# Composed weight stored by ScalarE, first transposes a quad apart, and another order of sums and scalings around the composition and the up product

## The chip, the cores and the metric

The kernel runs on the 8 cores of one Trainium2 chip. Each core works on one of eight sequences by itself and with the same program; nothing passes between cores. The time is that of the slowest core, in microseconds (us) on the device. On each core TensorE (PE) multiplies, VectorE (DVE) and ScalarE (ACT) work elementwise, GpSimd (POOL) does small sums and gathers, and SyncE (SP) issues most transfers. Each engine and each queue runs its instructions in the order in which they are written, and waits on semaphores for the others.

## The reference

```python
x = x + _layernorm(_L0_attn_ref(_layernorm(x), ...))     # first layer
x = x + _layernorm(_L0_ffn_ref(_layernorm(x), ...))      # second layer
# end of _L0_attn_ref (x: 4096 rows of 1024 per core)
h2 = _layernorm(x, ln2_g, ln2_b)
m = h2 @ W1 + b1                                         # 1024 -> 3072
m = jnp.square(jnp.where(m > 0, m, 0.01 * m))
x = x + m @ W2 + b2                                      # 3072 -> 1024
# _L0_ffn_ref
W1 = _compose_weight(fc1_logits, fc1_A, fc1_B)           # 1024 x 4096
W2 = _compose_weight(fc2_logits, fc2_A, fc2_B)           # 4096 x 1024
h = jax.nn.gelu(x @ W1)
return h @ W2
# _compose_weight: top 32 of 256 primitives, each of rank 64
w = jax.nn.softmax(vals)
return jnp.einsum('k,kir,kro->io', w, A[idx], B[idx])
```

The matrix products are done on bf16 tiles with sums in f32.

## The kernel before

The rows of a core form 32 blocks of 128 (NT = 32). The program has four stretches. In the first, to about 600 us, each block is normed, projected and carried through the gated attention, and weight W1 of the second layer is composed between (`compose`, stored to `w1c_scr` by ScalarE). In the second, to about 1349 us, the first layer's feed-forward part runs in 8 groups of 4 blocks: `up(g)`, 24 banks of eight 512-wide matmuls, then `down(u)` for its 4 blocks, 48 matmuls each, into psA or psB by turns.

Behind each `down(u)` a chain passes through the engines: `residual(u)` on VectorE adds the bias-corrected residual rows `xr` and takes statistics; POOL makes the reciprocal deviation (`rstd1` on `mvb`); ScalarE norms (`norm_y`); `stream(u)` on VectorE adds the rows of x and takes statistics; POOL again (`mvc`); ScalarE writes the normed bf16 rows (`norm_x1`); SyncE stores both (`store_x1`). POOL also adds the bias b2 to the loaded rows (`add_b2(u)`), in program order with its other work.

The third stretch composes W2 in 16 quads (`prod1` to `prod7`, quad q is one of 16 column pairs). A 2 x 2 block product is made with 7 products in place of 8 (Strassen's scheme in Winograd's form), so each quad needs sums of its operands ahead (`sum_b2` once: tb1, tb2, the difference in place of b12, tb4; `sum_a2(q, 0)` and `sum_a2(q, 1)` per quad into tiles sa) and sums of its results behind (`add_u`, `add_w`, `add_22`, `add_21`, `add_12` on VectorE, `copy_r` and `copy_11` on ScalarE). The A operand of a quad comes by two gathers of POOL (`gather_a2(q)`, three buffers blkb), issued when prod4 of two quads earlier is done. The B operand comes by 8 gathers (`gather_b2`, tiles stgb) that ScalarE scales (`scale_b2`, counted by `s_r2`). The four results of a quad lie in `wst2[q % 2]` and are stored to `w2c_scr` by `store_w2(q)` on SyncE. `copy_11(q)` and `add_22(q)` write that tile again and wait for the store of quad q-2 to land (`s_w2s`).

In the same SyncE queue stand, between the stores: `store_x1(31)`, the loads of the composed W1 (`load_w1(k, h)`, 1 MB each, k = 0 to 3), and `load_xT(G)`, four transposing transfers that bring 1024 normed rows as columns into `xraw`. Of each W1 part `sum_w1(k, 0..3)`, and of each group of rows `sum_x(G, 0..3)`, make the operand sums on VectorE.

The fourth stretch is the second layer: 4 groups G of 16 up quads (`quad1` to `quad7`, seven products of 4 matmuls, n = 16 G + i, J = 16 + n), whose gelus on ScalarE go to `g_scr` by `store_g`; then 16 pairs b of down products (`pair1` to `pair7`, 16 matmuls each, J = 80 + b) on `gT` (`load_g`) and the composed W2 (`load_w2(k)`, sums by `sum_w2(k, 0..3)`, counted by `s_ws2`; operand sums of gT by `sum_g(b, 0..3)`). `copy_r(80)` on ScalarE comes behind `gelu_rest(63)` and waits for the last up product.

The order on TensorE is written out. In the composition it is, for each q:

```python
prod1(q)
prod6(q)
prod4(q - 1)
prod5(q)
prod3(q - 1)
prod2(q)
prod7(q)
```

and the same with quads. `prod2` needs `copy_r` of its quad, `prod7` needs `add_u`, `prod4` needs `add_w`, `prod3` needs `add_22`, `prod6` needs the second sum of sa and, from two quads earlier, `add_21`. Semaphores `s_p1` to `s_p7` count the products; `s_p4.at(q)` is reached when prod4(q-1) is done.

## Time and profile before

| | |
|---|---|
| runs of the kernel | 2393.75, 2396.15, 2771.68 us (median 2396.15) |
| profiled execution | 2403.45 us; span of its slowest core (core 1) 2401.9 us |
| spans of the cores | 2352.0 to 2401.9 us |
| busy on core 1 | PE 2173.4 us (90%), DVE 1415.3 (59%), ACT 808.3 (34%), POOL 369.2 (15%) |
| HBM | 151 GB/s over the span |

The page gives busy time per engine, the span in 40 slices, the DMA queues, and the chain of work that ended last. In its slices TensorE is at nine tenths or more in nearly all, with dips at the start, near 600 to 720 us, near 1320 to 1380 us and at 1500 to 1560 us; the granted clock dips in the same slices. Times in the timeline and the chain are us from the span's start. In a timeline line the bracket holds the idle time of the engine ahead of the instruction and what ended it. In the timeline a group of 8 matmuls shows 1.89 us where the chain, which counts only what it adds, shows 1.73.

### The profile page before, as it was taken

How to read it: one execution, taken by the hardware profiler on the slowest of the kernel's cores; microseconds unless marked ns; L12 is line 12 of the kernel's file. 1: busy time of each engine (PE TensorE's matmuls, PEld its weight loads, DVE VectorE, ACT ScalarE, POOL GpSimd, SP SyncE). 2: the span in 40 equal slices, each digit the busy share in tenths (PEclk: the TensorE clock that was granted, in tenths of full speed). 3: DMA queues.
4: the chain of work that ended last, by engine and by line, in shares of the span. 5: the costliest groups of instructions: out<-in, count | busy, mean ns of one | idle time of the engine just before them, and what ended most of it. 6: DMA issues, size and time to landing. Idle time of an engine off the chain costs nothing.

```text
span 2401.9 us, 32177 instructions; the slowest of 8 cores (2352.0 to 2401.9 us)
## 1 busy us (share of the span) xinstructions
PE 2173.4 (90%) x10180; PEld 984.3 (41%) x10180; DVE 1415.3 (59%) x2207; ACT 808.3 (34%) x1091; POOL 369.2 (15%) x444
## 2 busy tenths in 40 slices
PE   2589999998579999999999799399999999999997
PEld 1234444443234444444444344134444444444443
DVE  5656666654365666567566655156665666555554
ACT  3453333322342454344345310014444442111111
POOL 1222111200113223223322311000000000000000
PEclk9789999999789999999999999699999999999999
DMA  7785555546973434434344679954545365444543
GB/s 187 183 208 131 124 130 136 119 96 170 249 160 123 130 112 138 139 103 135 123 110 158 163 148 199 88 143 112 127 119 123 86 187 180 162 184 163 183 164 123
DMA packets 238583, 349.32 MB, mean 145 GB/s; under 512 B 109521, under 2 KB 175057, under 8 KB 231761
## 3 DMA queue, kind: packets, MB, share of 16 engines
q1 hardware_dynamic: 219122, 282.24, 40.4%
q0 software_dynamic: 14688, 56.63, 13.7%
q10 hardware_dynamic: 4608, 8.39, 1.0%
q8 instruction: 86, 1.41, 0.2%
q14 instruction: 79, 0.65, 0.1%
HBM read 252.85 MB, written 109.05 MB: 151 GB/s over the span
## 4 chain that ended last, share of the span: by engine, by line
PE 82%; DMA 8%; SPq 4%; DVE 3%; issue 2%; ACT 1%; POOL 1%; DVEq 0%; ACTq 0%; POOLq 0%
PE psC L867 8%; PE psD L745 8%; PE psA L867 7%; PE psC L826 7%; PE psA L841 6%; PE psB L841 6%; PE psC L994 6%; PE psA L994 6%; PE psB L670 5%; PE psA L670 4%; PE psD L826 3%; PE psE L826 3%; PE psE L867 3%; PE psD L867 3%; SPq L448 3%; PE psE L994 2%
## 5 line engine op out<-in xcount | busy, mean ns | idle before, releaser
L745 PE MATMUL psD<-blk,resw 128*128 128x512 bf16 x880 | 213.5, 399 | 0.8 <-ACT wst L1670 0.8
L537 POOL TENSOR_TENSOR mva<-mva,powc 128x1 f32<-128x1 f32 x64 | 46.5, 727 | 1024.4 <-DVE mva L1102 1024.4
L826 PE MATMUL psC<-h2T,w1a_b 128*128 128x512 bf16 x768 | 175.4, 382 | 3.7 <-DMA h2T<-h2row 3.7
L1393 DVE SCALAR_TENSOR_TENSOR prel<-prel 128x512 f32<-128x512 f32 x192 | 133.9, 715 | 65.9 <-ACT prel L1772 65.7
L841 PE MATMUL psA<-w2a_b,mT 128*128 128x512 bf16 x768 | 168.8, 379 | 1.3 <-ACT mT L1777 0.7
L841 PE MATMUL psB<-w2a_b,mT 128*128 128x512 bf16 x768 | 168.4, 379 | 0.0
L745 PEld LDWEIGHTS psD<-blk,resw 128*128 128x128 bf16 x880 | 90.1, 103 | 114.2 <-issue 20.7
L670 PE MATMUL psB<-wo_b,hT 128*128 128x512 bf16 x512 | 120.3, 389 | 17.3 <-ACT wo_b L1635 16.5
L670 PE MATMUL psA<-wv_b,hT 128*128 128x512 bf16 x512 | 122.3, 394 | 9.4 <-ACT wv_b L1635 9.4
L1839 ACT ACTIVATE pb<-pb,mva 128x1024 f32<-128x1024 f32 x32 | 39.7, 1241 | 253.0 <-POOL mva L539 253.0
L826 PEld LDWEIGHTS psC<-h2T,w1a_b 128*128 128x128 bf16 x768 | 75.5, 98 | 95.5 <-issue 7.5
L841 PEld LDWEIGHTS psA<-w2a_b,mT 128*128 128x128 bf16 x768 | 74.9, 98 | 92.6 <-issue 2.7
L841 PEld LDWEIGHTS psB<-w2a_b,mT 128*128 128x128 bf16 x768 | 75.1, 98 | 90.6
L867 PE MATMUL psA<-xraw,w1p 128*128 128x512 bf16 x384 | 95.6, 384 | 12.8 <-DVE cu L1416 12.8
L1166 DVE TENSOR_TENSOR ob<-psB,bop 128x1024 f32<-128x1024 f32 x32 | 39.2, 1224 | 112.7 <-PE psB L670 112.5
L531 POOL TENSOR_TENSOR mv<-mv,powc 128x2 f32<-128x2 f32 x32 | 48.7, 1521 | 336.3 <-DVE mv L1097 334.2
L826 PE MATMUL psD<-h2T,w1a_b 128*128 128x512 bf16 x384 | 90.7, 379 | 4.9 <-ACT prel L1772 4.9
L867 PE MATMUL psC<-xraw,w1p 128*128 128x512 bf16 x384 | 94.2, 382 | 0.0
L826 PE MATMUL psE<-h2T,w1a_b 128*128 128x512 bf16 x384 | 90.7, 379 | 0.0
L1728 ACT ACTIVATE yb<-yb,mvb 128x1024 f32<-128x1024 f32 x32 | 39.7, 1240 | 146.6 <-POOL mvb L539 146.6
L1777 ACT ACTIVATE mT<-prel 128x512 bf16<-128x512 f32 x96 | 60.2, 627 | 85.6 <-DVE prel L1393 85.5
L994 PE MATMUL psC<-w2g,gT 128*128 128x512 bf16 x384 | 86.2, 381 | 0.0
(277 smaller groups left out, 3862.3 us busy)
## 6 DMA issues: line engine op xcount, KB each, us to landing
g_scr<-gst SPq DMA_DIRECT2D x64, 512.0 KB, 3.8
gT<-g_scr SPq DMA_DIRECT2D x16, 2048.0 KB, 7.6
xs<-x SPq DMA_DIRECT2D x32, 512.0 KB, 4.2
xb_scr<-xs SPq DMA_DIRECT2D x32, 512.0 KB, 3.3
xa<-xb_scr SPq DMA_DIRECT2D x32, 512.0 KB, 3.9
xr<-xb_scr SPq DMA_DIRECT2D x32, 512.0 KB
xo<-x SPq DMA_DIRECT2D x32, 512.0 KB, 4.2
x_scr<-x SPq DMA_DIRECT2D x32, 512.0 KB, 5.0
```

Source lines behind the costliest of these rows:

```text
L448: e.dma_start_transpose(xraw[G % 2][h].rearrange("p (c t) -> p c t", c=8)[:, :, j * 256:(j + 1) * 256], xn_d[o:o + 256, :]).then_inc(s_xnT ...
L531: e.tensor_tensor(m[:, 4:6], m[:, 2:4], powc, op=ALU.pow).then_inc(*po.up())
L537: e.tensor_tensor(m[:, 3:4], m[:, 2:3], powc[:, 0:1], op=ALU.pow).then_inc(*po.up())
L670: mm = e.matmul(ps[:, n * 512:(n + 1) * 512], hT[t % 6][:, c * 128:(c + 1) * 128], w[:, c * 1024 + n * 512:c * 1024 + (n + 1) * 512], star ...
L745: mm = e.matmul(cbank(j), resw[:, (i // 4) * 8192 + q * 512 + (i % 4) * 128:(i // 4) * 8192 + q * 512 + (i % 4 + 1) * 128], blk[n % 2][:, ...
L826: mm = e.matmul(fcb[j % 4], w1a_b[:, c * HA + fb * 128:c * HA + (fb + 1) * 128], h2T[g % 2][:, c * 512:(c + 1) * 512], start=(c == 0), sto ...
L841: mm = e.matmul(psAB[u % 2][:, n * 512:(n + 1) * 512], mT[:, fb * 512 + i * 128:fb * 512 + (i + 1) * 128], w2a_b[:, fb * 1024 + n * 512:fb ...
L867: mm = e.matmul(bank[:, 0:n], lhs(i), rhs[:, i * n:(i + 1) * n], start=(first and i == 0), stop=(i == k - 1), skip_group_check=not first)
L994: mm = e.matmul(bank, lhs(i), rhs(i), start=(first and i == 0), stop=(i == 15), skip_group_check=not first)
L1393: v.scalar_tensor_tensor(pr, pr, 0.01, pr, op0=ALU.mult, op1=ALU.max).then_inc(s_lk, 1)
L1728: a.activation(yb[u % 2], yb[u % 2], AF.Identity, bias=m[:, 4:5], scale=m[:, 3:4]).then_inc(s_yn, 1)
L1777: a.activation(mT[:, (fb - 1) * 512:fb * 512], prel[(i - 1) % 4], AF.Square).then_inc(s_sqa, 1)
```

## The change

- `store_w2` moves from SyncE to ScalarE: the store of quad q-1 stands behind `copy_11(q)`, that of quad 15 behind the first `gelu_11`.
- SyncE, freed of the stores, issues `load_xT(0, n)`, n = 0 to 3, one at each of `s_p4.at(4)` to `at(7)` (before: all four behind the store of quad 8), and the first four `load_w1` at `s_p4.at(8)` to `at(11)` (before: behind the stores of quads 4 to 7).
- `sum_w1(0, ..)` and `sum_w1(1, ..)` move from quads 7 to 14, one each, to quads 11 to 14, two each; `sum_x(0, ..)` from quads 14 and 15 to 13 and 14. `sum_w1(2, ..)` and `(3, ..)` move from up quads 0 to 7 to 3 to 10.
- ScalarE scales six of the eight B parts ahead of `norm_y(28)` and the last two behind `norm_x1(28)` (before: 3, 2 and 3). `sum_b2` is cut into four steps: tb1 and tb2 behind `residual(29)` (before: behind `residual(30)`), the difference behind the group loop, tb4 behind `sum_a2(0, 0)` (before: behind quad 0).
- Block 30: `norm_y(30)` stands ahead of the composition on ScalarE, `stream(30)` behind the sums of quad 0, `norm_x1(30)` in quad 1. Block 31: b2 is added by VectorE in quad 1, ahead of `residual(31)`; before, POOL added it and `residual(31)` stood in quad 0. `norm_y(31)` moves from quad 1 to 2. `stream(31)` stays in quad 3. POOL's `rstd1` calls follow.
- At the down seam `sum_w2(2, 2)` and `(2, 3)` move behind `add_12(79)`, `sum_g(0, 1)` ahead of `sum_w2(3, 1)`; TensorE's first pair runs pair1(0), quad4, quad3, pair2(0), pair6(0), pair5(0), pair7(0), pair1(1), pair4(0), pair3(0) (before: pair1(0), quad4, quad3, pair6, pair2, pair7, pair5, pair4, pair3, then pair1(1)).

```diff
@@ -441,17 +441,11 @@
 
-            def load_xT(G):
-                for h in range(2):
-                    for j in range(2):
-                        o = G * 1024 + h * 512 + j * 256
-                        e.dma_start_transpose(xraw[G % 2][h].rearrange("p (c t) -> p c t", c=8)[:, :, j * 256:(j + 1) * 256],
-                                              xn_d[o:o + 256, :]).then_inc(s_xnT, 16)
-
-            def store_w2(q):
-                e.wait_ge(*s_c11.at(q + 1))
-                e.wait_ge(*s_c12.at(q + 1))
-                e.dma_start(w2c_d[:, q * 2048:(q + 1) * 2048], wst2[q % 2]).then_inc(s_w2s[q % 2], 16)
+            def load_xT(G, n):
+                h, j = n // 2, n % 2
+                o = G * 1024 + n * 256
+                e.dma_start_transpose(xraw[G % 2][h].rearrange("p (c t) -> p c t", c=8)[:, :, j * 256:(j + 1) * 256],
+                                      xn_d[o:o + 256, :]).then_inc(s_xnT, 16)
 
@@ -477,30 +471,31 @@
 
-            for q in range(16):
-                store_w2(q)
-                if q == 3:
-                    store_x1(NT - 1)
-                    for p in range(2):
-                        e.wait_ge(s_x1s[p], 16 * 16)
-                        e.wait_ge(s_xns[p], 16 * 16)
-                if 4 <= q < 8:
-                    load_w1((q - 4) // 2, q % 2)
-                if q == 8:
-                    load_xT(0)
+            store_x1(NT - 1)
+            for p in range(2):
+                e.wait_ge(s_x1s[p], 16 * 16)
+                e.wait_ge(s_xns[p], 16 * 16)
+            for q in range(4, 8):
+                e.wait_ge(*s_p4.at(q))
+                load_xT(0, q - 4)
+            for q in range(8, 12):
+                e.wait_ge(*s_p4.at(q))
+                load_w1((q - 8) // 2, q % 2)
             e.wait_ge(*s_p3.at(16))
...
                 load_w1(3, h)
-            load_xT(1)
+            for j in range(4):
+                load_xT(1, j)
             for n in range(64):
...
                     e.wait_ge(*s_p4.at(quad(G, 0)))
-                    load_xT(G + 1)
+                    for j in range(4):
+                        load_xT(G + 1, j)
                 if n == 20:
@@ -644,18 +639,21 @@
                         rstd1(mv3[u % 2], s_var3, u + 1, s_rs3)
-                        rstd1(mv4[u % 2], s_var4, u + 1, s_rs4)
                         if u + 2 < NT:
+                            rstd1(mv4[u % 2], s_var4, u + 1, s_rs4)
+                        if u + 3 < NT:
                             add_b2(u + 2)
...
             gather_a2(2)
-            rstd1(mv3[1], s_var3, NT, s_rs3)
+            rstd1(mv4[0], s_var4, NT - 1, s_rs4)
             for q in range(3, 16):
...
                 gather_a2(q)
+                if q == 3:
+                    rstd1(mv3[1], s_var3, NT, s_rs3)
                 if q == 5:
@@ -1017,7 +1015,7 @@
                 if b == 0:
-                    e.wait_ge(*s_ws2.at(14))
+                    e.wait_ge(*s_ws2.at(12))
                 e.wait_ge(*s_sg.at(4 * b + 2))
@@ -1068,14 +1066,21 @@
             for b in range(16):
-                pair1(b)
+                if b != 1:
+                    pair1(b)
                 if b == 0:
...
                     quad3(3, 15)
-                pair6(b)
-                pair2(b)
-                pair7(b)
-                pair5(b)
+                    pair2(0)
+                    pair6(0)
+                    pair5(0)
+                    pair7(0)
+                    pair1(1)
+                else:
+                    pair6(b)
+                    pair2(b)
+                    pair7(b)
+                    pair5(b)
                 pair4(b)
@@ -1351,11 +1356,13 @@
                 if i == 0:
+                    v.wait_ge(s_r2, 6)
+                    v.tensor_tensor(tb1, b12, b11, op=ALU.subtract).then_inc(*s_tb.up())
+                elif i == 1:
                     v.wait_ge(s_r2, 8)
-                    v.tensor_tensor(tb1, b12, b11, op=ALU.subtract).then_inc(*s_tb.up())
                     v.wait_ge(*s_tb.at(1))
                     v.tensor_tensor(tb2, b22, tb1, op=ALU.subtract).then_inc(*s_tb.up())
-                elif i == 1:
+                elif i == 2:
                     v.tensor_tensor(b12, b22, b12, op=ALU.subtract).then_inc(*s_tb.up())
@@ -1399,13 +1406,15 @@
                         residual(4 * g + i)
-                    if 4 * g + i == NT - 2:
+                    if 4 * g + i == NT - 3:
                         sum_b2(0)
-                    if i < 3:
+                        sum_b2(1)
+                    if 4 * g + i < NT - 2 and i < 3:
                         stream(4 * g + i)
+            sum_b2(2)
             v.wait_ge(s_f2, NT)
             sum_a2(0, 0)
-            sum_b2(1)
+            sum_b2(3)
 
@@ -1458,7 +1467,7 @@
                 t1, t2, t4 = (t.rearrange("p (q m) -> p q m", q=4) for t in w2t[k])
-                n = 4 * k
+                n = 4 * k + (0 if k < 3 else -2)
                 if i == 0:
@@ -1542,9 +1551,6 @@
                     sum_a2(0, 1)
-                if q == 15:
-                    sum_x(0, 2)
-                    sum_x(0, 3)
                 if q + 1 < 16:
@@ -1552,15 +1558,21 @@
                 if q == 0:
-                    sum_b2(2)
+                    stream(NT - 2)
+                if q == 1:
+                    v.wait_ge(s_xr[1], 256)
+                    v.tensor_tensor(xr[1], xr[1], b2bc, op=ALU.add).then_inc(s_xrb, 1)
                     residual(NT - 1)
...
                     stream(NT - 1)
-                if 7 <= q < 15:
-                    sum_w1((q - 7) // 4, (q - 7) % 4)
-                if q == 14:
-                    sum_x(0, 0)
-                    sum_x(0, 1)
+                if q in (11, 12):
+                    sum_w1(0, 2 * q - 22)
+                    sum_w1(0, 2 * q - 21)
+                if q in (13, 14):
+                    sum_w1(1, 2 * q - 26)
+                    sum_w1(1, 2 * q - 25)
+                    sum_x(0, 2 * q - 26)
+                    sum_x(0, 2 * q - 25)
 
@@ -1578,10 +1590,12 @@
                     sum_w2(3, 0)
+                    sum_g(0, 1)
                     sum_w2(3, 1)
-                    sum_g(0, 1)
-                if n < 8:
-                    sum_w1(2 + n // 4, n % 4)
+                if 3 <= n < 7:
+                    sum_w1(2, n - 3)
+                if 7 <= n < 11:
+                    sum_w1(3, n - 7)
                 if G < 3 and i in (13, 14):
@@ -1589,10 +1603,12 @@
                 if G == 3 and i == 14:
-                    for m in range(4):
-                        sum_w2(2, m)
+                    sum_w2(2, 0)
+                    sum_w2(2, 1)
             add_21(79)
             add_12(79)
+            sum_w2(2, 2)
+            sum_w2(2, 3)
             for b in range(16):
@@ -1777,15 +1793,16 @@
                     a.wait_ge(s_f1, 24 * NG)
-                    for q in range(3):
+                    for q in range(6):
                         scale_b2(q)
...
                     if i < 3:
-                        norm_y(u)
-                        norm_x1(u)
+                        if u < NT - 2:
+                            norm_y(u)
+                            norm_x1(u)
                     if g == NG - 1:
-                        for q in ((3, 4), (5, 6, 7), (), ())[i]:
+                        for q in ((6, 7), (), (), ())[i]:
                             scale_b2(q)
@@ -1804,15 +1821,25 @@
 
+            def store_w2(q):
+                a.wait_ge(*s_c11.at(q + 1))
+                a.wait_ge(*s_c12.at(q + 1))
+                a.dma_start(w2c_d[:, q * 2048:(q + 1) * 2048], wst2[q % 2]).then_inc(s_w2s[q % 2], 16)
+
+            norm_y(NT - 2)
             for q in range(16):
...
                 if q == 1:
+                    norm_x1(NT - 2)
+                if q == 2:
                     norm_y(NT - 1)
...
                     norm_x1(NT - 1)
+                if q >= 1:
+                    store_w2(q - 1)
 
@@ -1843,6 +1870,8 @@
                 gelu_11(n)
+                if n == 0:
+                    store_w2(15)
             gelu_rest(63)
...
```

## Rows read from the trace of the kernel before

**Rows 1.** The list of cores: span and mean granted TensorE clock

```profile
core 1: 2401.9 us, clock 0.958
...
core 3: 2352.0 us, clock 0.967
```

**Rows 2.** Who waited for whom, core 1, TensorE: us in total, times, longest

```profile
PE psE L867 <- DVE wstb L1431: 37.6, 1, 37.6
...
PE psA L867 <- DVE cu L1416: 12.8, 4, 5.8
...
PE psC L867 <- DVE tb L1362: 1.8, 1, 1.8
```

**Rows 3.** The same list for core 5

```profile
PE psE L867 <- DVE wstb L1431: 32.4, 1, 32.4
```

**Rows 4.** Chain that ended last, core 1, in order: start us, us, what

```profile
1480.74 8.15 SPq L448
...
1514.35 30.77 SPq L448
1545.28 5.32 DMA w2c_scr<-wstb
```

**Rows 5.** Timeline, core 1, composition: start, us, engine, line, operation, [idle <-releaser]

```profile
1550.69 0.69 DVE L1431 TENSOR_TENSOR wstb<-cw,psE 128x512 bf16<-128x512 f32 x1 [42.84 <-DMA w2c_scr<-wstb]
...
1551.53 3.24 PE L867 MATMUL psE<-resw,sa 128*128 128x512 bf16 x8 [37.56 <-DVE wstb L1431]
```

**Rows 6.** DMA queues of core 1, 1480 to 1545 us: packets, MB, share

```profile
q0 software_dynamic: 1086, 3.97, 52.6%
```

**Rows 7.** DMA queues and issues of core 0, 1477 to 1500 us

```profile
q0 software_dynamic: 531, 1.91, 50.6%
...
w2c_scr<-wstb SPq DMA_DIRECT2D x2, 512.0 KB, 8.4
```

**Rows 8.** Timeline of SyncE's queue on core 0

```profile
1477.46 22.14 SPq L448 DMA_TRANSPOSE xraw<-xn_scr  x4
```

**Rows 9.** Timeline, core 1, seam from the first layer's down product

```profile
1326.49 1.23 DVE L1347 TENSOR_TENSOR x<-yb,xo 128x1024 f32<-128x1024 f32 x1 [4.72 <-ACT yb L1728]
...
1329.70 1.23 DVE L1337 TENSOR_TENSOR yb<-psB,xr 128x1024 f32<-128x1024 f32 x1
...
1349.72 2.29 DVE L1355 TENSOR_TENSOR tb<-resw 128x4096 bf16<-128x4096 bf16 x1 [5.10 <-ACT resw L1739]
1350.91 3.29 POOL L576 TENSOR_TENSOR xr<-xr,b2bc 128x1024 f32<-128x1024 f32 x1 [8.37 <-DMA xr<-xb_scr]
1352.11 4.24 DVE L1357 TENSOR_TENSOR tb<-resw,tb 128x4096 bf16<-128x4096 bf16 x1
...
1363.68 3.30 PE L867 MATMUL psC<-tb,sa 128*128 128x512 bf16 x8 [12.46 <-DVE sa L1376]
```

**Rows 10.** Timeline, core 1, first up quads

```profile
1611.29 1.23 DVE L1448 TENSOR_TENSOR w1s<-w1p 128x2048 bf16<-128x2048 bf16 x1 [7.45 <-DMA w1p<-w1c_scr]
...
1613.26 1.87 PE L867 MATMUL psA<-xraw,w1p 128*128 128x512 bf16 x4 [5.83 <-DVE cu L1416]
```

**Rows 11.** Chain that ended last, core 1, behind that wait

```profile
1615.12 3.41 PE psC L867 x8
...
1624.95 0.86 PE psC L867 x4
```

**Rows 12.** Timeline, core 1, seam into the second layer's down product

```profile
1992.74 1.23 DVE L1466 TENSOR_TENSOR w2t<-w2g 128x2048 bf16<-128x2048 bf16 x1 [2.62 <-DMA w2g<-w2c_scr]
...
1998.32 1.86 PE L867 MATMUL psA<-xraw,w1p 128*128 128x512 bf16 x4 [4.67 <-DVE cu L1416]
...
2005.88 3.62 PE L994 MATMUL psC<-w2t,sg 128*128 128x512 bf16 x16
```

**Rows 13.** Timeline of ScalarE, core 1, copies of two neighbouring quads

```profile
1408.74 0.60 ACT L1805 ACTIVATE wstb<-psA 128x512 bf16<-128x512 f32 x1 [7.98 <-PE psA L867]
...
1420.83 0.60 ACT L1805 ACTIVATE wstb<-psC 128x512 bf16<-128x512 f32 x1 [7.98 <-PE psC L867]
```

## The prediction

> **What bounds the kernel now.** I read the page first: TensorE is the busiest engine in nearly every slice, so time can come only from its idle stretches and from the matmuls that run at the lower clock after one. The list of cores shows that core 1 sets the time with 2401.9 us while core 3 needs 2352.0 [rows 1]: there is a common path, and something that hits some cores only. The list of who waits for whom gives the idle stretches of TensorE on core 1: 37.6 us once behind VectorE's wstb, 12.8 us in four pieces behind cu, 1.8 us behind tb [rows 2], and 12.46 us once behind sa [rows 9]. The same list for core 5 has the large one too, 32.4 us [rows 3].
>
> Place B, the large wait. In the chain of what ended last, SyncE issues the four transposes of load_xT(0) from 1480.7 to 1545.1, 64 us, the last alone 30.8 [rows 4]. The store of quad 9 stands behind them on SyncE's queue, is issued at 1545.3 and lands 5.3 us later. VectorE waits 42.8 us for that landing, since its sum writes the tile that is stored, and TensorE 37.6 us for VectorE [rows 5].
>
> Place A, the seam into the composition. POOL's add of b2 for row block 31 waits 8.4 us for its transfer and runs to 1354.2 [rows 9]. Behind it on POOL stands the rstd of block 30, behind that norm_y(30) on ScalarE, then stream(30) on VectorE, then sum_a2(0,0), for which TensorE idles. tb1 and tb2 are late as well: tb1 waits 5.1 us for the last scaling, tb2 ends at 1356.4 [rows 9].
>
> Place C, the first up quads. sum_w1(2,0) waits 7.45 us for a load that was issued just before [rows 10]; add_u stands behind it, and TensorE idles 5.83 us before quad 1's quad7 [rows 10]. Place D, the seam into the down product: the four sums of w2 block 2, after 2.6 us for their load, stand ahead of add_u(79), and TensorE idles 4.67 us [rows 12].
>
> **The change part by part.**
>
> 1. Stores on ScalarE, transposes from quad 4 on, a quad apart. Behind a transpose SyncE then holds only loads, and what needs them, sum_w1 and sum_x, is moved later too. B goes: 37.6 us, and the clock, since the 8 matmuls after it took 3.24 us [rows 5] where 8 at full clock take 1.73 (twice 0.86, [rows 11]): 1.5. Sum 39.1 us. ScalarE issues the 16 stores; even if one held it a whole microsecond, it idles 8.0 us before each copy_11 [rows 13]: nothing. The price is a wait. Store q-1 is issued behind copy_11(q), at 1409.4 in the quad of [rows 13], and copy_11(q+1), due at 1420.8, waits for its landing: 11.4 us later. On core 0 two such stores beside transposes and gathers took 8.4 us [rows 7]. Some 7 us more are free: copy_r of the next quad is due two products (3.5 us) later, and its reader prod2 four products after that, with a sum on VectorE between. I take nothing. The transposes still overlap gathers, but one at a time. On core 0 all four were issued in 22 us [rows 8] with no wait like B, and a quad lasts 12.1 us (the distance of the copies, [rows 13]). Nothing here; a gain is excluded, the upper price is rival 1.
>
> 2. Seam A. b2 of block 31 is added on VectorE in quad 1, so POOL no longer holds block 30 up; stream(30) moves behind the sums of quad 0, stream(31) stays in quad 3; scalings 0 to 5 run before norm_y(28), 6 and 7 before norm_y(29); tb1 and tb2 follow residual(29). On VectorE a stream or a residual with its statistics takes 3.2 us (1326.49 to 1329.70, [rows 9]), a sum of tb's shape 2.3. From 1329.7: residual(29) 3.2, tb1 and tb2 4.6, stream(29) 3.2, residual(30) 3.2, the b12 difference 2.3, with 1.5 us of waits for norm_y(29): 1347.7. TensorE reaches prod6(0) at 1363.7 less 12.5, 1351.2, and frees VectorE for the first sa one product earlier, at 1349.5; two sums of 0.7 us [rows 5] end at 1350.9. The wait goes, with the slow clock behind it (3.30 against 1.73) and the 1.8 us for tb4, which now comes ahead of quad 0's sums: 15.8 us. In quads 0 to 2 VectorE has nine sums of 0.69, 6.2 us of 12.1, plus 3.2 for stream(30), or 1.2 + 3.2 for b2 and residual(31): it fits. If the scalings came 10 us late, the term would be 5.
> tb2 took 4.24 us beside POOL's 3.29 us add, tb1, of the same shape, 2.29 [rows 9]; in the new place POOL has gathers or nothing. The Trainium skill (SBUF — State Buffer, section "SBUF: two separate sides") says that VectorE and GpSimd share one port pair as an exclusive lock, the loser blocking for the whole instruction. By it tb2 would take up to 3.3 us more if an add met it again, and the sum be 1 to 2 us smaller; by the row and the new order, nothing.
>
> 3. Place C. w1 blocks 2 and 3 are summed from quads 3 and 7 on and needed in quads 8 and 12. The load is back at 1611.3 [rows 10]; an up quad is seven products of 0.86, 6.0 us, so quad 3 ends near 1622. The 5.83 us go, and the clock: 1.87 + 3.41 us for 12 matmuls that take 0.86 + 1.73 at full clock, and 0.4 behind them: 3.1 [rows 10, 11]. Sum 8.9 us. In composition quads 13 and 14 VectorE has four sums of 1.2 us [rows 10] on top of 6.2: 11.1 us of 12.1. Laid along the products, add_u still comes 1.9 us ahead of prod7. Nothing.
>
> 4. Place D. Two sums instead of four: add_u(79) comes 2.3 us earlier, the wait is 2.4 instead of 4.67. But pair2(0) now stands directly behind quad3(3,15) and needs copy_r(80), which on ScalarE stands behind the gelus of add_21(79) and add_12(79). From the landing at 1992.7 VectorE has 11.7 us of sums up to the end of add_12(79), ScalarE 1.2 us more: pair2(0) starts near 2005.8, with 3.5 us of idleness ahead of it. Before, pair6(0) started at 2005.9 [rows 12] with the same seven products to come. Gain nothing. The clock may fall after 3.5 us: it did not after 1.8 us, it did after 5.8 [rows 2, 10]; 0 to 3 us by what it cost at C. I take 1 us lost.
>
> Sum: 39.1 + 15.8 + 8.9 - 1 = 62.8 us. The profiled execution took 2403.45 us, which gives 2340.6. The median of the runs shown is 7.3 us lower: if that is a shorter wait at B it goes away with it, if it lies elsewhere it stays. I take a little over a third of it: **2338 us**. By the same sum core 5 (32.4 at B) and core 3 end no later, core 3 near 2330.
>
> **The rivals.**
>
> Rival 1: the transposes still starve the gathers. On core 1 the software queue, the gathers, moved 3.97 MB in 65 us [rows 6], 61 GB/s; a quad needs 1.05 MB in 12.1 us, 87 GB/s. If a lone transpose runs as these did, 16 us each, a quad's gathers take 16.5 us; four of them, less a product of slack, cost up to 16 us. For it: core 5 has such a stretch as well. Against: core 0 moved 1.91 MB in 23 us beside the same four [rows 7], 83 GB/s, and core 1's first transpose took only 8.15 us, the fourth 30.8 [rows 4]; the slowness grows with what is queued. Time 2348 to 2354, with a store caught in it up to 2360.
> The Trainium skill (DMA: Bandwidth & Descriptors, section "Issuing engines are not separate DMA queues") speaks for this one: DMAs of different engines run on the same 16 DMA engines and interleave, so a second issuing engine saves sequencer time only. By it the wait behind SyncE goes and the contention stays.
>
> Rival 2: seam A keeps most of its wait, because tb2 needs all eight scalings and the last two stand behind norm_x1(28). The wait for the last scaling was 5.1 us [rows 9]; with as much again for what is queued behind, 10 us: 2348.
>
> Rival 3, slower than before: ScalarE stops behind its own stores. If a store takes L us to land, each of 14 quads loses L less 18.4 (11.4 + 7). From L = 23 us on that eats the whole gain, from 26 us the time is near 2445. For it: the crowded stretch of [rows 6]. Against: 8.4 us [rows 7].
>
> Rival 4: the change does nothing at B, since the transposes hold the tile, not the queue: 2377. The chain shows the store issued late and landing in 5.3 us [rows 4], which leaves it little.
>
> **How the numbers follow.** Forecast 0.62, nine tenths of it in 2327 (core 3's path, less some) to 2347; rival 1 0.22, rival 2 0.09, rival 3 0.03, rival 4 0.04. A range of 2327 to 2360 takes in rivals 1 and 2 and leaves out about 0.15. The line for 2%, about what a measurement of this kernel can tell from no change, is 2348.2: below it lie most of the forecast, a quarter of rival 1 and nearly half of rival 2. Faster 0.66, same 0.32, slower 0.02.
>
> **What would show it.** Right: on L867 TensorE has no wait over 3 us from the seam A to quad 63, and two near 2.4 and 3.5 us at D; copy_11 waits for w2c_scr little or never; no sum_w1 waits for its load; the cores lie within 12 us of each other. Rival 1: prod1 or sum_a2 waits for blkb between quads 5 and 9. Rival 2: a wait for sa or tb at the first prod6. Rival 3: copy_11 waits for w2c_scr in many quads. The prediction is wrong above all if one core of eight still has transposes slow enough to reach TensorE.

## The result, and the profile after

The kernel after took 2372.74 us (median of 5 runs, 2356.45 to 2379.39) against 2398.62 for the kernel before (median of 5, the highest 2771.68); ratio 0.9889, 95% interval 0.9844 to 0.9934. The gain is clear of the noise, but it is under 2%, which the forecast counted as "same" and gave 0.32. It is a little under half of what was forecast: 2372.7 in place of 2338, above the range's end of 2360. Runs in which the cores of one die, at a lower granted clock, took over 1% longer than the others, such as the 2771.68 us of the kernel before, are left out of the ratios, and of the times of the experiments below.

The profiled execution took 2356.45 us, the shortest of all runs of the kernel after. The list of its cores (compare [rows 1]):

```profile
core 0: 2338.0 us, clock 0.971
...
core 4: 2354.9 us, clock 0.968
...
core 7: 2352.8 us, clock 0.969
```

Who waited for whom, core 4, TensorE, 1330 to 2010 us: total, times, longest (compare [rows 2, 3]):

```profile
PE psC L865 <- ACT cr L1818: 6.0, 1, 6.0
PE psC L865 <- DMA blkb<-a2t,idxh: 4.5, 1, 4.5
PE psC L992 <- ACT pb L1818: 3.3, 1, 3.3
PE psA L865 <- ACT wstb L1822: 3.3, 1, 3.3
PE psA L865 <- DVE cu L1425: 2.6, 3, 1.8
PE psC L865 <- ACT wstb L1822: 1.2, 1, 1.2
PE psC L865 <- DVE sa L1383: 1.0, 1, 1.0
```

The wait of 37.6 us is gone, and of the 12.5 us for sa 1.0 is left. In their place stand waits that were not there: for `blkb` (gathers) in the composition, for `cr` in the first up quads, for `pb` in the down product. The two lines with ScalarE's `wstb` are waits for gathers too, as place B shows. Core 0 has only those for cr, cu, pb and sa.

**Where the time went.** The timeline of TensorE gives the composition on each core, from prod1(0) to the first up product. Core 4:

```profile
1343.26 1.89 PE L865 MATMUL psC<-resw,blkb 128*128 128x512 bf16 x8
...
1548.28 1.03 PE L865 MATMUL psC<-xraw,w1p 128*128 128x512 bf16 x4
```

And core 0:

```profile
1339.50 1.89 PE L865 MATMUL psC<-resw,blkb 128*128 128x512 bf16 x8
...
1530.58 1.03 PE L865 MATMUL psC<-xraw,w1p 128*128 128x512 bf16 x4
```

205.0 us and 191.1 us. The same two instructions of the kernel before stand at 1349.33 and 1594.32 on core 1 (245.0 us, with wait B) and at 1346.44 and 1551.97 on core 0 (205.5, without B). So seam A gave 14.4 us (205.5 - 191.1), and on core 4 new waits took 13.9 back (205.0 - 191.1). Core 7 took 201.4 us, with 7.3 us of waits for blkb; the other six took 191.0 or 191.1. From core 1 before to core 4 after, the span fell by 47.0 us: 6.1 before the composition, which belongs to no step, 40.0 in it, 1.0 behind it (807.6 to 806.6), where 7.9 had been forecast.

Seam A, timeline of core 4 (compare [rows 9]): tb1 and tb2 now end at 1332.5, the first sa stands right behind stream and residual, and TensorE idles 1 us.

```profile
1330.20 2.29 DVE L1364 TENSOR_TENSOR tb<-resw,tb 128x4096 bf16<-128x4096 bf16 x1 [0.88 <-ACT resw L1755]
...
1345.30 0.69 DVE L1383 TENSOR_TENSOR sa<-sa,blkb 128x1024 bf16<-128x1024 bf16 x1
...
1346.14 1.89 PE L865 MATMUL psC<-tb,sa 128*128 128x512 bf16 x8 [0.99 <-DVE sa L1383]
```

Place B, core 4, the queues of SyncE and POOL, then ScalarE, VectorE and TensorE (compare [rows 4, 5, 8]):

```profile
1408.80 50.34 SPq L447 DMA_TRANSPOSE xraw<-xn_scr  x4
...
1419.58 0.95 POOL L565 DMA_INDIRECT blkb<-a2t,idxh  x1 [9.90 <-PE psA L865]
...
1453.67 0.60 ACT L1822 ACTIVATE wstb<-psC 128x512 bf16<-128x512 f32 x1 [12.06 <-DMA w2c_scr<-wstb]
...
1454.48 0.69 DVE L1381 TENSOR_TENSOR sa<-blkb 128x1024 bf16<-128x1024 bf16 x1 [5.85 <-DMA blkb<-a2t,idxh]
1454.50 3.57 PE L865 MATMUL psA<-resw,blkb 128*128 128x512 bf16 x8 [3.28 <-ACT wstb L1822]
...
1474.14 3.52 PE L865 MATMUL psC<-resw,blkb 128*128 128x512 bf16 x8 [4.49 <-DMA blkb<-a2t,idxh]
```

Gathers are issued every 12.1 us on the product that also releases the transposes. By 1408.8, when the last x rows were stored, two of the four releases had passed, so the transposes are issued at 1408.8, 1418.0, 1424.5 and 1444.1, each as soon as the last one is out of the queue. On all eight cores the first two were released before they could be issued; on six cores the four then took 24.5 to 33.1 us of the queue and stalled nothing, on cores 4 and 7 they took 50.3 and 53.0. Why some cores become slow and others not stays open.

TensorE's waits are all for gathers. The profile puts those at 1454.50 and at 1438.97 (1.16 us) down to ScalarE's copy_11, but the product that waits there, prod1, needs the copy_11 of two quads earlier, which had long been done, and the gather of its own quad. VectorE's first sum of that quad waits for the same gather and starts within 0.02 us of TensorE both times. So on core 4 TensorE waited 8.9 us for gathers (1.2 + 3.3 + 4.5), and the lower clock behind the two longer waits (8 matmuls in 3.57 and 3.52 us in place of 1.89) makes up most of the rest of the 13.9. ScalarE's copy_11 did wait for landings: it stood idle 10.0, 12.1 and 12.9 us where 8.0 is usual, so it came 2 to 5 us late; TensorE lost nothing by that.

What the DMA engines do meanwhile, core 4, 1418 to 1460 us in 40 slices (busy tenths; GB/s), with the medians from issue to landing:

```profile
DMA  9999988999000399999999899999907999999999
GB/s 147 166 238 152 249 10 179 260 40 44 20 16 20 70 202 273 269 273 197 228 195 139 123 216 246 265 225 232 182 12 23 23 23 24 27 27 28 16 11 27
...
q1 hardware_dynamic: 6283, 1.58, 64.7%
...
w2c_scr<-wstb ACTq DMA_DIRECT2D x3, 512.0 KB, 15.2
...
blkb<-a2t,idxh POOLq DMA_INDIRECT x6, 19.4
xraw<-xn_scr SPq DMA_TRANSPOSE x3, 22.2
```

In the last eleven slices, 12 us, the engines are busy at nine tenths in all but two and move 11 to 28 GB/s. q1 is SyncE's queue, here almost nothing but transposes: over the whole window its 6283 packets with 1.58 MB took 64.7% of the 16 engines' time.

Place C, core 4 (compare [rows 10, 11]), the queue of SyncE, ScalarE, TensorE and VectorE:

```profile
1557.05 21.05 SPq L447 DMA_TRANSPOSE xraw<-xn_scr  x4
1578.37 17.20 SPq L458 DMA_DIRECT2D g_scr<-gst  x5
...
1583.44 0.60 ACT L1847 ACTIVATE gst<-psA 128x512 bf16<-128x512 f32 x1 [9.23 <-DMA g_scr<-gst]
...
1584.67 3.57 PE L865 MATMUL psC<-xraw,w1p 128*128 128x512 bf16 x8 [6.00 <-ACT cr L1818]
...
1584.76 0.69 DVE L1425 TENSOR_TENSOR cu<-cr,psC 128x512 f32<-128x512 f32 x1 [7.62 <-ACT cr L1818]
```

SyncE's `store_g(0)` stands behind the four transposes of `load_xT(1)` and is issued at 1578.4. gelu_11 of quad 3 writes the gst buffer (one of three) that this store reads, copy_r stands behind that gelu, and TensorE waits 6 us. All 8 cores have this wait, 4.6 to 7.9 us.

Place D, core 4:

```profile
1947.87 1.02 PE L865 MATMUL psA<-xraw,w1p 128*128 128x512 bf16 x4 [1.76 <-DVE cu L1425]
...
1957.40 5.30 PE L992 MATMUL psC<-w2g,gT 128*128 128x512 bf16 x16 [3.33 <-ACT pb L1818]
1962.54 3.62 PE L992 MATMUL psC<-w2t,sg 128*128 128x512 bf16 x16
```

The new order costs the forecast wait, 3.33 us, and 1.7 us of slow clock (5.30 against 3.62 for 16 matmuls).

### The profile page after: what moved, and what is told of

It reads as the page before. It is cut to its first block, busy times and chain, and to the rows that moved or that the text cites. A ratio compares the mean times of both kernels' runs of the same rounds, so it can differ in the third digit from the quotient of the medians.

```text
span 2354.9 us, 32186 instructions; the slowest of 8 cores (2335.7 to 2354.9 us)
## 1 busy us (share of the span) xinstructions
PE 2173.2 (92%) x10180; PEld 983.6 (42%) x10180; DVE 1414.7 (60%) x2208; ACT 807.9 (34%) x1091; POOL 369.4 (16%) x443
## 4 chain that ended last, share of the span: by engine, by line
PE 84%; DMA 8%; DVE 2%; issue 2%; ACT 1%; SPq 1%; POOL 1%; DVEq 0%; ACTq 0%; POOLq 0%
PE psC L865 8%; PE psD L743 8%; PE psA L865 8%; PE psC L824 7%; PE psA L839 7%; PE psB L839 6%; PE psC L992 6%; PE psA L992 6%; PE psB L668 5%; PE psA L668 4%; PE psD L824 4%; PE psE L824 4%; PE psD L865 3%; PE psE L865 3%; PE psE L992 2%; PE psD L992 2%
```

## The experiments

"The composition" is, as above, the time from prod1(0) to the first up product; "the up quads" are from there to pair1(0). Kernels were compared with the kernel before on the same chip: its median was 2405.2 us for experiments 1 to 4, 2400.6 for 5 to 8, 2400.3 for 9 to 12. A time is a median; the stretches and waits are those of one profiled execution.

**1. The transposes of the first rows as plain loads.**

```diff
-                e.dma_start_transpose(xraw[G % 2][h].rearrange("p (c t) -> p c t", c=8)[:, :, j * 256:(j + 1) * 256],
-                                      xn_d[o:o + 256, :]).then_inc(s_xnT, 16)
+                dst = xraw[G % 2][h].rearrange("p (c t) -> p c t", c=8)[:, :, j * 256:(j + 1) * 256]
+                if G == 0:
+                    e.dma_start(dst, xn_d[o:o + 256, :].rearrange("(p a) (b t) -> p (a b) t", a=2, b=4)).then_inc(s_xnT, 16)
+                else:
+                    e.dma_start_transpose(dst, xn_d[o:o + 256, :]).then_inc(s_xnT, 16)
```

> The changed kernel with the four transposing transfers of row group 0 replaced by plain ones of the same bytes into the same tile, at the same places of SyncE's queue (the first 1024 rows of the second layer are then computed on untransposed data). Theory T (it is the transposing that slows down beside the gathers): the composition from its first product to the first up product takes 191 us on all eight cores, no waits for blkb or for w2c_scr, in every run; span of the slowest core 2340 to 2348 us, ratio to before 0.975 to 0.98. Rival S (the store's wait on ScalarE, or mere bytes, is what stalls): two or so cores of eight still show 201 us or more, and the median stays near 2372.

2358.0 us, ratio 0.9817 (0.9741 to 0.9892). The composition took 190.2 to 191.1 us on all 8 cores, with no wait for blkb or wstb. Same bytes, same queue and the same releases: it is the transposing that slows the others. Core 0's plain loads landed in 9.6 us (median), core 4's transposes above in 22.2. The time missed the expected 2340 to 2348: the up quads kept their wait for cr, 5.6 to 7.8 us, which experiment 4 explains.

**2. The stores back on SyncE**, one transpose behind each of those of quads 4 to 7, one load of W1 behind each of those of quads 8 to 11.

```diff
+            for q in range(16):
+                store_w2(q)
...
-            for q in range(4, 8):
-                e.wait_ge(*s_p4.at(q))
-                load_xT(0, q - 4)
+                if 4 <= q < 8:
+                    load_xT(0, q - 4)
```

> The changed kernel with the stores of the composed weight back in SyncE's queue, in the order store(q), then one transpose in quads 4 to 7, then one W1 load in quads 8 to 11. Tells the spacing from the change of queue. Theory T: on cores with fast transposes no difference, composition 191 us; on cores with slow ones each store stands behind one transpose of 8 to 20 us, so the wait is longer than with ScalarE's store by up to the issue time of a transpose, 210 to 235 us; median 2375 to 2395. Rival S (ScalarE's late store is the cause of the stalls): fewer and shorter stalls than the changed kernel, median under 2365.

The expectation of a longer composition was wrong. 2356.2 us, ratio 0.9809 (0.9734 to 0.9884), composition 190.2 to 191.1 us on all 8 cores. SyncE and POOL on core 0:

```profile
1418.56 0.32 SPq L453 DMA_DIRECT2D w2c_scr<-wstb  x1
1418.94 7.08 SPq L447 DMA_TRANSPOSE xraw<-xn_scr  x1
1430.64 0.33 SPq L453 DMA_DIRECT2D w2c_scr<-wstb  x1
1431.01 7.23 SPq L447 DMA_TRANSPOSE xraw<-xn_scr  x1
```

```profile
1414.92 0.95 POOL L571 DMA_INDIRECT blkb<-a2t,idxh  x1 [8.20 <-PE psC L871]
...
1427.01 0.95 POOL L571 DMA_INDIRECT blkb<-a2t,idxh  x1 [9.89 <-PE psA L871]
```

The store ahead of it holds each transpose until 4 us after the gathers' issue, and the transposes stand 12.1 us apart. So the stores need not be on ScalarE for the composition to be short.

**3. One transpose in flight.**

```diff
                 e.wait_ge(*s_p4.at(q))
+                if q > 4:
+                    e.wait_ge(s_xnT, 16 * (q - 4))
                 load_xT(0, q - 4)
```

> The changed kernel, but SyncE waits for each transpose of group 0 to land before it issues the next. Theory N (the slowness grows with the number of transposes queued; in the changed kernel they stand back to back for 35 us although each has its own mark): stalls vanish or stay under 3 us a core, composition 191 to 194 us, median 2345 to 2352. Rival T1 (already one transpose beside the gathers can fall into the slow form): one to three cores of eight still take 201 to 225 us, median 2365 to 2378.

2359.6 and 2363.4 us, two runs, too few for a ratio. The composition took 190.2 to 199.4 us, and five cores still waited for blkb, 1.0 to 6.3 us in all. That is less than in the changed kernel, but the waits are not gone, as was expected, and the time lies above the expected 2345 to 2352.

**4. The second rows' transposes between the stores of g.**

```diff
-            for j in range(4):
-                load_xT(1, j)
             for n in range(64):
                 store_g(n)
+                if n in (0, 2, 4, 6):
+                    load_xT(1, n // 2)
```

> The changed kernel with the four transposes of row group 1 moved from ahead of the first store of gelu results to behind stores 0, 2, 4 and 6. Theory Q (in the changed kernel store 0 stands behind these four on SyncE's queue, ScalarE waits for its tile in up quad 3, TensorE behind it): the wait of 5 to 8 us in front of quad 2 or 3 is gone on all cores, the up stretch shrinks from 400 to 404 us to 391 to 396. Rival (the wait has another cause, such as the load of W1 block 2): it stays. The median falls by the same 8 us, to about 2365, the stalls of the composition being as before.

The wait for cr went on all 8 cores and the up quads took 392 to 399 us. But four cores had compositions of 202 to 224 us, with the four first transposes issued over 79 us on the worst, and the time was 2376.5 where about 2365 was expected, ratio 0.9861 (0.9797 to 0.9925). On three of the four cores the waits are for gathers. On the worst, 19.2 us are waits behind a store: VectorE's add_22 waited for the landing of a store that ScalarE had issued, and TensorE for add_22:

```profile
PE psE L865 <- DVE wstb L1440: 14.0, 2, 11.3
PE psD L865 <- DVE wstb L1440: 5.2, 1, 5.2
```

The edit lies behind the composition, so these stalls should be the changed kernel's own, in an execution where more cores met them.

**5. The release of the first transposes 4 us later**, stores still on ScalarE.

```diff
-                e.wait_ge(*s_p4.at(q))
+                e.wait_ge(*s_c12.at(q + 1))
                 load_xT(0, q - 4)
```

> The changed kernel, stores still on ScalarE, with one edit: SyncE issues transpose q-4 of the first rows when add_12(q) is done (q = 4 to 7), in place of when prod4(q-1) is done, that is some 5 us later in each quad and not in the moment in which the gathers of POOL are issued. Theory (spacing and phase against the gathers decide, not the queue that the stores are in): no wait of TensorE for blkb and none of copy_11 for a store's landing over 2 us; composition 190 to 193 us on all 8 cores; the first up quads keep their wait of 5 to 9 us; time as with the stores on SyncE, 2355 to 2366. Rival (it is the store on SyncE's queue, ahead of each transpose, that keeps them apart from the gathers and from each other): waits as in the changed kernel, composition up to 205 us on one to three cores, time 2360 to 2380.

2356.2 us, ratio 0.9818 (0.9756 to 0.9880). Composition 191.1 to 195.7 us, no wait for wstb, one wait for blkb of 1.4 to 2.8 us on five cores near quad 10. Experiment 2, with the stores on SyncE, had the same time and much the same ratio. This one line is the difference from the kernel of experiment 6, whose worst composition took 213.4 us. What is left stands where the W1 loads are still released together with the gathers; that those cause it was not tried.

**6. The changed kernel beside them.**

> The changed kernel itself, unchanged, beside the others on this chip. Theory: composition 191 us on most cores and 200 to 225 on one to three, each with waits for blkb or for w2c_scr between quads 4 and 8; up quads with the wait for cr of 5 to 9 us; 2360 to 2385, ratio to before 0.984 to 0.994. If all 8 cores here show 191 us, the stall is rarer than the first profile of it suggests, and a part of its 32 us above the forecast must come from elsewhere.

2383.9 us, ratio 0.9915 (0.9878 to 0.9953); all seven runs, 2362.9 to 2387.2, lie above all four of experiment 5, 2355.0 to 2359.0. In the profiled execution (2374.9), three cores at 191 us, one at 193, four at 203 to 213, one more than expected. Core 3, the slowest:

```profile
PE psA L865 <- DMA blkb<-a2t,idxh: 16.3, 1, 16.3
PE psC L865 <- ACT cr L1818: 11.4, 1, 11.4
```

**7. b2 of block 31 back on POOL.**

```diff
-                        if u + 3 < NT:
+                        if u + 2 < NT:
                             add_b2(u + 2)
...
-                    v.tensor_tensor(xr[1], xr[1], b2bc, op=ALU.add).then_inc(s_xrb, 1)
```

> The changed kernel with the add of b2 to row block 31 back on POOL, at its old place behind the rstd of block 29 (before that of block 30), and VectorE's add taken out. All else of the seam into the composition stays as changed. Theory (POOL's add, waiting for its transfer, is what held block 30 and through it TensorE): POOL's rstd of block 30 comes 4 to 10 us later; norm_y(30) stands ahead of copy_r(0) on ScalarE now, so copy_r(0) and add_u(0) are late and TensorE idles 2 to 8 us in quad 0 behind cr or cu; composition 193 to 200 us. Rival (the early sums tb1, tb2 and the earlier scalings alone brought the gain): no idleness over 1.5 us in quad 0, composition 191.

2377.1 us, one run. The wait was right in size and wrong in place: TensorE waited not for cr but for the first sa, 3.0 to 3.2 us on six cores (1.1 and 1.2 on the others). Of the three cores without a stall at B, the two with that wait took 193.8 and 194.7 us, the third 191.3. POOL and VectorE on core 5:

```profile
1350.40 2.65 POOL L571 TENSOR_TENSOR xr<-xr,b2bc 128x1024 f32<-128x1024 f32 x1 [3.83 <-DMA xr<-xb_scr]
```

```profile
1350.76 2.83 DVE L1381 TENSOR_TENSOR sa<-blkb 128x1024 bf16<-128x1024 bf16 x1
1353.69 0.69 DVE L1383 TENSOR_TENSOR sa<-sa,blkb 128x1024 bf16<-128x1024 bf16 x1
```

norm_y(30) came 7.1 us behind prod1(0) here (1356.7 against 1349.6), and 2.3 us behind it on core 4 of the kernel after (1345.5 against 1343.3); TensorE did not notice. So of A's 14.4 us the add's removal is worth 2.7 to 3.6 (193.8 and 194.7 less 191.1) once the rest is changed, from two cores of one execution; the reordering of block 30, the scalings and the tb sums bring the other 11 or so together, and were not tried one by one.

**8. Experiments 2 and 4 together.**

> The changed kernel with the 16 stores back in SyncE's queue (store q, then one transpose of the first rows behind the stores of quads 4 to 7, one load of W1 behind those of quads 8 to 11) and with the four transposes of the second 1024 rows one behind each of the stores of up quads 0, 2, 4 and 6 in place of all four ahead of store 0. Theory (what stalls the composition is that the transposes of the first rows stand nearly back to back and start with the gathers; what stalls the first up quads is store 0 behind four transposes): composition 191 us on all 8 cores as with the stores on SyncE alone, and no wait for cr or cu over 2 us in up quads 0 to 3, so 5 to 9 us less there: all cores 2335 to 2350, the time about 2350, ratio to before 0.972 to 0.982. Rival (the composition's stalls come whenever the later transposes are moved, by the data order of the chip): waits for blkb in quads 4 to 8 on several cores, 2365 to 2385 again.

2345.1 us, ratio 0.9765 (0.9681 to 0.9848); composition 191.0 to 191.2, up quads 392.6 to 395.6 (402.5 to 404.9 in experiment 2), no core over 2344.1 us in the profiled execution. TensorE on core 0:

```profile
PE psA L871 <- DVE cu L1431: 4.2, 3, 2.0
PE psC L998 <- ACT pb L1824: 3.3, 1, 3.3
PE psC L871 <- DVE sa L1389: 1.0, 1, 1.0
```

**9. The kernel before with the spaced transposes,** and with the four loads of W1 behind the stores of quads 8 to 11. On VectorE sum_w1(0), sum_w1(1) and sum_x(0) stand at quads 11 to 14, as in the diff of the change.

```diff
                 if 4 <= q < 8:
-                    load_w1((q - 4) // 2, q % 2)
-                if q == 8:
-                    load_xT(0)
+                    load_xT1(0, q - 4)
+                if 8 <= q < 12:
+                    load_w1((q - 8) // 2, q % 2)
```

> The kernel before with one part of the change alone: on SyncE one transpose of the first rows behind each of the stores of quads 4 to 7 and one load of W1 behind those of quads 8 to 11 (before: the loads at 4 to 7 and all four transposes behind store 8), and sum_w1(0), sum_w1(1) and sum_x(0) at quads 11 to 14. Stores stay on SyncE; seams and up quads as before. Theory (the distance between transposes alone removes the wait at B): no wait of TensorE for wstb, cw or blkb over 2 us on any core; composition 205 us on all 8 cores (before: 205 to 208 on five, 231 to 245 on three), the wait of 12 us for sa at the seam and that of 4 to 9 us at the first up quads stay; slowest core 2360 to 2372, time near 2368, ratio 0.98 to 0.99. Rival (the stores have to leave SyncE): a store still stands behind a slow transpose, waits for wstb of 10 us or more on some core, 2385 to 2400.

2363.5 us, ratio 0.9828 (0.9727 to 0.9929). No wait for wstb or blkb; composition 205.9 to 207.6 us on all 8 cores. (Two cores of its profile ran the up quads at a lower granted clock; see the end.) Place B goes with the stores where they were: moving them to ScalarE is not what removes it. The ratio is no worse than that of the whole change.

**10. Experiments 5 and 4 together.**

> The changed kernel, stores on ScalarE, with both edits: transpose q-4 of the first rows when add_12(q) is done (q = 4 to 7), and the four transposes of the second rows one behind each of store_g(0), (2), (4), (6). Theory: the two gains add, since they lie in different stretches: composition 191 to 196 us, quads 393 to 396, so the time lies 2 to 5 us above that of the form with the stores on SyncE (2345.7): 2346 to 2352. Rival (as when only the second edit was made, the first stretch becomes worse): composition over 200 us on some core, 2365 or more.

2345.7 us, ratio 0.9768 (0.9666 to 0.9870); composition 191.0 to 197.8, up quads 392 to 401. Both gains are there, each in its own stretch. Five cores keep a wait for blkb, 0.3 to 4.8 us. The ratio is that of experiment 8, so the place of the stores makes no difference that these runs can tell.

**11. Experiment 8 with the old down seam.**

> The best form so far (stores on SyncE, both sets of transposes spaced) with the down seam as in the kernel before: order of the first pair, sums of w2 block 2 ahead of add_u(79), sum_g(0, 1) behind sum_w2(3, 1). Theory (part D is worth about nothing): the wait for cu before quad 63's prod7 is 4 to 5 us in place of 2, that for pb before pair1 1.8 us or none in place of 2.2 to 3.3; up quads 2 us longer, pairs 3 to 4 us shorter; the sum within 2 us of 2345.7, so 2343 to 2348. Rival (the new order is worth its 2.3 us of add_u): 2347 to 2350 with pairs as long as with the new order.

2340.1 us (four runs, 2337.5 to 2341.0), ratio 0.9728 (0.9655 to 0.9801): the lowest of all, and lower than expected. The intervals of 8, 10 and 11 overlap. TensorE on core 0:

```profile
PE psA L871 <- DVE cu L1424: 7.8, 3, 4.1
PE psC L871 <- DVE sa L1382: 1.0, 1, 1.0
```

The wait before quad 63's quad7 is 4.1 us in place of 1.9, the wait for pb is gone, the down pairs take 388.8 to 390.3 us in place of 393.1 to 394.7. Up quads and pairs together are 2.3 us shorter (median of the cores, 785.4 against 787.7); the rest of the 5.0 us between the medians lies outside these stretches or between the chips.

**12. The kernel before with the later sum_w1(2) and (3) alone.**

```diff
-                if n < 8:
-                    sum_w1(2 + n // 4, n % 4)
+                if 3 <= n < 7:
+                    sum_w1(2, n - 3)
+                if 7 <= n < 11:
+                    sum_w1(3, n - 7)
```

> The kernel before with sum_w1(2, ..) and (3, ..) moved from up quads 0 to 7 to 3 to 10, and nothing else. Theory (behind the wait for the load of W1 stands a second one, for SyncE's store_g(0) behind the four transposes): the wait for cu before quad 1's prod7 does not go but changes its name, to copy_r (cr), 4 to 9 us, and the up quads take as long as before, 402 to 407 us. Rival (the load was the only cause): no wait over 2 us in up quads 0 to 3, up quads 394 to 398 us.

The wait changed its name and stayed. TensorE on core 0:

```profile
PE psA L867 <- DVE cu L1416: 9.5, 3, 5.7
PE psC L867 <- ACT cr L1803: 7.3, 1, 7.3
```

The up quads took 402.7 to 410.8 us, as before. Its time, 2393.7 us (one run), has B in it.

## Why the prediction was wrong

- **Place A held.** Forecast 15.8 us, measured 14.4. Of the 1.4 us between, 1.0 is the wait that is left. The list of causes leaned too much on POOL's add, which was worth 3 or so (experiment 7).
- **Place B failed at "the transposes still overlap gathers, but one at a time ... Nothing here".** They were released on the product that issues the gathers, and where two releases had passed before the last x rows were stored, they were issued back to back. That is the mechanism of rival 1, with its sign (waits for blkb) and nearly its price (up to 16 us; 13.9 on core 4, up to 22 in experiment 6). By the rival's own figures, 1.05 MB at 61 GB/s, a quad's gathers take 17.2 us and not 16.5, and its price is nearly 19 us. It was given 0.22, because core 0 had stood four transposes without a wait [rows 7, 8]; eight cores draw that lot at each execution, and the slowest counts. "The prediction is wrong above all if one core of eight still has transposes slow enough to reach TensorE" is what came.
- **"I take nothing" for the ScalarE stores held for TensorE in the profile after.** On core 4 the stores landed in 15.2 us (median of three) where 8.4 had been read, and copy_11 came 2 to 5 us late, inside the slack that was reckoned. It held no longer where the transposes were slower still: on one core of experiment 4 TensorE waited 19.2 us behind a store, on one of experiment 7 12.3 us. What failed was crediting the move: ScalarE as the place of the stores was worth nothing (experiments 2, 9 and 10); what B needed was the other release of the transposes.
- **Place C failed at "the 5.83 us go".** The price was right: spacing load_xT(1) took 8.9 us off the up quads (median 403.3 in experiment 2, 394.4 in 8) where 8.9 was forecast. What failed was asking what is late next on SyncE's queue. The wait for the W1 load hid a wait for store_g(0) behind four transposes, which the changed kernel keeps (experiments 4 and 12). No rival had it, though load_xT(1) stands in the diff.
- **Place D was right in its waits** (2.4 and 3.5 forecast, 1.8 and 3.3 measured on core 4) and in its sign; 1 us lost was forecast, 2.3 is the difference of experiments 8 and 11. The clock fell behind the second wait (1.7 us), as forecast, but it had fallen behind the one long wait of the old order too (1.4 us on core 0 of experiment 11). The new order has 1.1 us more of waits at the seam (1.9 and 3.3 against 4.1); the rest of the 2.3 is not explained.
- **The sum.** From 2338 to 2372.7 are 34.7 us. C accounts for 8.9 (by experiments 2 and 8), A and D for some 3, the part of the median's lead that was taken for 2.6. The other 20 or so are put down to B on the slowest core; on another chip it was 27.7 us (2383.9 less 2356.2, experiments 6 and 5). Experiment 8, without B and C, still lies 7 us above 2338; the kernel before took 2 to 3 us more on its chip.

The forecast cited the Trainium skill (DMA: Bandwidth & Descriptors, section "Issuing engines are not separate DMA queues"), by which a second issuing engine saves sequencer time only. The trace agrees: the contention stayed, 19.4 us (median) for a gather on core 4.

## What to carry to other kernels

Taking what stands behind a slow transfer off its queue removes the wait in the queue, not the contention. Where a transposing transfer shares the DMA engines with gathers, what worked here was one per period, released some us after the gathers. A release that has already passed when the queue gets to it lets several go at once: choose one that comes late enough. When a wait is removed, look through every queue that passes the same spot for the next thing that is late, SyncE's above all. A stall that hits some of eight cores, and others in each execution, must be priced as the worst of eight, not as what most cores show. And where the profile names the releaser of a wait, look whether the instruction needs it at all: here it named a copy, and a gather was late.

## What the runs showed of the hardware

- Transposes beside gathers can bring the DMA engines nearly to a stop: on core 4 they were busy at nine tenths while 11 to 28 GB/s moved. On six of the eight cores the same transposes did no harm. Plain loads of the same bytes in the same place did not do it, and neither did transposes 12.1 us apart, released 4 us behind the gathers: 11.4 us (median) to landing on core 0 of experiment 5, with waits for blkb of at most 2.8 us later on. The Trainium skill (Advanced Engine Details and Errata, section "X-Bar Transpose (TRN2)") says that transposing transfers are as fast as regular ones: 11.4 against 9.6 us is near that; 22.2 us on core 4 is not, and there the measurement decides. Experiments 3 and 5 don't separate distance from phase.
- A POOL add of 2.65 us held back VectorE's first sum in experiment 7: begun at 1350.76, while POOL worked from 1350.40 to 1353.05, it took 2.83 us in place of 0.69 and ended 0.54 us behind POOL. The Trainium skill (SBUF — State Buffer, section "SBUF: two separate sides") has the two engines lock each other out for a whole instruction; the trace agrees. In the kernel before, tb2 took 4.24 us beside that add and tb1 2.29 without it.
- The granted clock can fall and stay low with nothing idle. In experiment 9 TensorE waited for cu in the first up quads, 7.6 us on core 6, and the clock fell, as on the other cores. Cores 0 to 5 were at 1.00 again from 1580 on. On core 6 the clock was up for some 3 us (4 matmuls in 1.03 us at 1576.19 and 1577.05), then it fell to 0.81, which is neither of the levels 0.5 (1.2 GHz) and 1.0 (2.4 GHz) that the waits above show, and stayed there until near 1740, with TensorE busy all the time since 1571.8. Core 7 had 0.81 until near 1740 too. Core 6: window, its length, busy us of PE, PEld, DVE, ACT, POOL, granted clock, DMA share, GB/s:

```profile
1580.00:1590.00 10.00, 9.91 (x39) 4.16 (x39) 5.62 (x8) 4.15 (x8) 0.00 (x0) 0.81 1.07 217
...
1600.00:1700.00 100.00, 99.38 (x376) 41.42 (x381) 53.36 (x75) 39.67 (x69) 0.00 (x0) 0.81 0.25 71
```

  Core 0 had 1.00 there with TensorE as busy (99.53 us), and ran 456 matmuls in that window where core 6 ran 376. It cost cores 6 and 7 some 28 us each, in that one execution. Why the clock stayed low stays open.
